# Reordered parts of an attention and mixture-of-experts kernel: router chain, second products, pair 2 and the last projection

## The chip, the cores and the metric

One Trainium2 chip, all 8 cores, each with one sequence of the batch. The metric is the device time of the slowest core in microseconds (us), the median of the runs.

## The reference

Per sequence x of 512 tokens by 128 channels:

```
y   = layernorm(x)
qkv = y @ W_qkv + b_qkv                         # 16 heads of 64
out = softmax(q k^T / 8) v                      # per head
x   = x + out @ W_out + b_out
z   = layernorm(x)
logits = z @ gate_w.T                           # 8 experts
top 2 of (logits + beta); c = sigmoid(logits) at these two, else 0
x   = x + sum_e c[e] * (silu(z G_e) * (z U_e)) D_e + the same with one shared expert, unweighted
```

Everything is float32 in and out. Matrix products are done in split form: each operand is a high part (rounded to the fp32r format, or f16 for probabilities and V) plus a low part (the rest), and a product is three matmuls: high*high, high*low, low*high.

## The kernel before

**Layout.** Eight pairs of heads, u = 0 to 7 ("units"), then the tail of the last pair, then nine experts n = 0 to 8, of which 0 is the shared one. Activations are held channels by tokens (128 x 512). TensorE (PE) multiplies; ScalarE (ACT) makes high parts by a copy and does exp and silu; VectorE (DVE) makes low parts, maxima, norms and products; GpSimd (POOL) makes low parts of probabilities, weights and hidden values; SyncE's queue (SP) issues all DMAs. There is no scheduler: each engine's program is one list written out by hand, and engines wait for each other by counting semaphores. So the order of calls in a list is the order of the work, and whatever stands behind a waiting instruction on its engine waits too.

**Unit 0 and pair 2.** For pair u, `pe_qk` writes q and k products to PSUM; `act_hi(u, s)` (L667) copies the high part with s = 0 for q and 1 for k, `dve_lo(u, s)` (L735) makes the low part from the same bank and the high part. V comes in chunks: `pe_v(i)`, `act_vh(i)` (L676), `dve_vl(i)` (L742). `put(sp, u, h)` (L866 to L870) moves the parts of a pair to where the scores read them: it waits for q's low and k's high part, and ahead of its fourth DMA for k's low part. At the end of unit 0 VectorE does lo(2,0), lo(2,1), vl(2) and the normalisation of head 0 of pair 0 (`dve_norm_head`, L769 and L772); ScalarE does hi(2,0), hi(2,1), vh(2), then the exponentials of unit 1. TensorE's unit 1 begins, behind scores(1,0), with `pe_max_early`: it waits for both high parts of pair 2, that normalisation and vl(2), then multiplies (L376) for the row maxima of pair 2 (VectorE, L750).

**Tail of attention.** GpSimd copies the last head pair's output to a high part `oT[:, 0]` (L1091, counts s_osp to 1) and makes the low part `oT[:, 1]` (L1093, s_osp 2). TensorE waits for s_osp 2, does the last projection in three matmuls, and transposes the normalised tokens: `ln_transpose(2)` is the first half of the tokens, `ln_transpose(3)` the second. Between them stand `keep_warm` transposes of the identity into a bank that nobody reads (L341). High parts of the transposed halves: half 2 by VectorE (`xT_high_vector`, L235), half 3 by ScalarE (`xT_high`, L231) behind a load of the silu table (L1259). Low parts: VectorE (`xT_low`, L239).

**Router and experts.** `logits(0)` and `logits(1)` are six small matmuls each, for two tiles of tokens each. ScalarE takes Tanh of them (L1262), then VectorE goes through the router chain in small steps (L1135 to L1156, the last two write the parts of c to `c_hl`). Then TensorE transposes c (L935), VectorE copies it (L1178), and `bcast(n)` (L895) spreads the row of one expert over the partitions. `router_steps` holds the step count that TensorE waits for.
`up(n)` is for each half k of the 256 hidden channels a gate (three matmuls, L186 to L188) and a value product; `down(n)` six matmuls (L944 to L946), three for each k. ScalarE: `silu(n,k)` (L1269), `h_high(n,k)` (L966). VectorE: for n of 1 and more `scaled(n,k)` (L1163, silu times c, waits for the broadcast), then `product(n,k)` (L1169, times the value). For experts 6 to 8 the low parts of weights are made in halves by VectorE behind the products of experts 1 to 6 (`late_low`, L273). GpSimd: `h_low(n,k)` (L972), which `down` waits for. On TensorE `down(n-1)` stands behind `up(n)`. gate(n+1,k) waits for silu(n,k), value(n+1,k) for product(n,k). The last expert is done in halves of tokens (L985, L991, L1191).

In this stage logits(1) stand behind gate(0,0) on TensorE, the transposes of c behind value(1,0), and bcast(1) behind gate(1,1); on VectorE product(0,0) and product(0,1) both stand behind the whole router chain.

## Time and profile before

| what | value |
|---|---|
| runs shown | 169.6, 170.63, 170.91 us; median 170.63 |
| the profiled execution's own time | 171.12 us |
| its span (slowest core, core 1) | 169.3 us |
| spans of the cores 0 to 7 | 167.3, 169.3, 169.3, 167.0, 167.3, 167.4, 167.3, 167.5 us |
| granted TensorE clock, core 1 | 1.000 |
| busy on core 1: TensorE, VectorE, ScalarE, GpSimd | 159.6, 119.5, 118.7, 117.0 us |

The profile is of one execution on its slowest core. Times count from the start of the span. A row of the view in order of time has start, busy time, engine, line and operation, destination and sources with the shape, and in brackets the idle time of the engine ahead of it and what ended it; "x2" is two instructions in a row, their time from first start to last end. A matmul's busy time includes its way through the pipeline, so the next one is issued before it ends. 1.000 of the granted clock is 2.4 GHz.

### The profile page before, as it was taken

The numbers are of one execution on the slowest core, as the hardware profiler recorded it, in microseconds if no ns is written. First come the engines' busy times: TensorE is split into PE (matmuls) and PEld (weight loads), VectorE is DVE, ScalarE is ACT, GpSimd is POOL, SyncE is SP. The second block draws the span as 40 slices with busy tenths as digits, with TensorE's granted clock in tenths as the row PEclk, the third lists the DMA queues.
The fourth block names the chain that finished last, engine by engine and source line by source line (L and its number), as shares of the span: only waits on it lengthen the run. The fifth ranks groups of instructions, "written<-read, shape, count | busy, mean of one in ns | idle before, by whom it ended". The sixth has DMA issues, their size and how long they took to land.

```text
span 169.3 us, 3694 instructions; the slowest of 8 cores (167.0 to 169.3 us)
## 1 busy us (share of the span) xinstructions
PE 159.6 (94%) x1414; PEld 121.7 (72%) x1414; DVE 119.5 (71%) x207; ACT 118.7 (70%) x167; POOL 117.0 (69%) x83
## 2 busy tenths in 40 slices
PE   6798999899999999999999899999897999999993
PEld 6575677678668578668667488977685877777762
DVE  6527776668768766976877936555846999899674
ACT  3447797799988998989979976982635556465570
POOL 5109995996898999997997559793404456666662
PEclk9999999999999999999999999999999999999999
DMA  6890396493495595793893996200000000000001
GB/s 73 244 306 1 73 217 180 90 214 72 119 227 127 140 208 128 183 206 81 207 217 71 226 220 183 100 0 6 0 0 2 0 0 4 0 0 0 0 0 62
DMA packets 7489, 17.72 MB, mean 105 GB/s; under 512 B 1272, under 2 KB 2096, under 8 KB 7472
## 3 DMA queue, kind: packets, MB, share of 16 engines
q1 hardware_dynamic: 7472, 17.49, 43.0%
q8 instruction: 11, 0.18, 0.4%
q14 instruction: 6, 0.05, 0.1%
HBM read 6.18 MB, written 0.26 MB: 38 GB/s over the span
## 4 chain that ended last, share of the span: by engine, by line
PE 72%; DVE 9%; ACT 5%; SPq 4%; DMA 4%; issue 3%; POOL 2%; DVEq 0%; ACTq 0%
PE scores L420 8%; PE scores L421 6%; PE scores L186 5%; PE scores L188 5%; PE scores L187 5%; PE ox_bank L186 4%; PE ox_bank L432 3%; PE ox_bank L944 3%; PE ox_bank L376 3%; PE ox_bank L433 3%; PE ox_bank L434 3%; PE ox_bank L187 2%; PE ox_bank L188 2%; DMA xn<-x 2%; PE ox_bank L945 2%
## 5 line engine op out<-in xcount | busy, mean ns | idle before, releaser
L711 POOL TENSOR_TENSOR prob<-e,prob 128x1024 f16<-128x1024 f32 x29 | 62.1, 2145 | 13.4 <-ACT prob L698 13.0
L697 ACT ACTIVATE e<-scores 128x1024 f32<-128x1024 f32 x31 | 31.8, 1025 | 8.4 <-PE scores L421 4.5
L972 POOL TENSOR_TENSOR qk<-prob,qk 128x512 fp32r<-128x512 f32 x16 | 20.7, 1294 | 22.5 <-ACT qk L966 22.5
L698 ACT ACTIVATE prob<-scores 128x1024 f16<-128x1024 f32 x31 | 31.8, 1025 | 0.0
L420 PE MATMUL scores<-qk 128*128 128x512 f32 (+1 forms) x64 | 25.4, 405 | 0.2 <-DMA qk<-m_row 0.2
L421 PE MATMUL scores<-qk 65*128 65x512 f32 (+1 forms) x64 | 23.1, 369 | 0.0
L432 PE MATMUL ox_bank<-v_hl,prob 128*128 128x65 f16 x224 | 22.8, 193 | 0.2 <-DVE mx L750 0.2
L433 PE MATMUL ox_bank<-v_hl,prob 128*128 128x64 f16 x224 | 22.7, 195 | 0.0
L434 PE MATMUL ox_bank<-v_hl,prob 128*128 128x65 f16 x224 | 22.6, 192 | 0.0
L432 PEld LDWEIGHTS ox_bank<-v_hl,prob 128*128 128x128 f16 x224 | 20.5, 96 | 2.6 <-DVE mx L750 1.5
L750 DVE TENSOR_REDUCE mx<-ox_bank 128x2 f32<-128x1024 f32 x14 | 17.2, 1225 | 5.5 <-PE ox_bank L376 5.0
L433 PEld LDWEIGHTS ox_bank<-v_hl,prob 128*128 128x128 f16 x224 | 20.7, 97 | 0.1
L434 PEld LDWEIGHTS ox_bank<-v_hl,prob 128*128 128x128 f16 x224 | 20.8, 99 | 0.0
L1269 ACT ACTIVATE e<-scores 128x512 f32<-128x512 f32 x18 | 10.8, 598 | 12.6 <-PE scores L188 12.6
L750 DVE TENSOR_REDUCE mx<-qk_bank 128x2 f32<-128x1024 f32 x14 | 17.1, 1220 | 2.6 <-PE qk_bank L376 2.6
L420 PEld LDWEIGHTS scores<-qk 128*128 128x128 f32 x64 | 12.1, 189 | 6.6 <-issue 5.4
L186 PE MATMUL scores<-xT,w_exp 128*128 128x512 f32 x36 | 14.5, 402 | 0.8 <-DVE prob L1169 0.8
L188 PE MATMUL scores<-xT,w_exp 128*128 128x512 f32 x36 | 14.1, 391 | 0.0
L187 PE MATMUL scores<-xT,w_exp 128*128 128x512 f32 x36 | 14.1, 391 | 0.0
L1163 DVE TENSOR_TENSOR e<-qk_bank,e 128x512 f32<-128x512 f32 x16 | 11.0, 686 | 3.9 <-ACT e L1269 3.0
L421 PEld LDWEIGHTS scores<-qk 65*128 65x128 f32 x64 | 12.2, 190 | 1.2
L1169 DVE TENSOR_TENSOR prob<-scores,e 128x512 f32<-128x512 f32 x17 | 11.7, 691 | 1.4
(220 smaller groups left out, 386.0 us busy)
## 6 DMA issues: line engine op xcount, KB each, us to landing
qk<-nat SPq DMA_DIRECT2D x14, 384.0 KB, 4.0
qk<-nat SPq DMA_DIRECT2D x42, 128.0 KB, 3.9
raw<-experts SPq DMA_DIRECT2D x9, 384.0 KB, 3.6
raw<-wv SPq DMA_DIRECT2D x1, 512.0 KB, 6.2
raw<-wqk SPq DMA_DIRECT2D x1, 512.0 KB, 7.8
raw<-wo SPq DMA_DIRECT2D x1, 512.0 KB, 8.6
xn<-x SPq DMA_DIRECT2D x2, 128.0 KB, 3.2
raw<-wqk SPq DMA_DIRECT2D x1, 256.0 KB, 6.7
```

The source lines that it names most:

```text
L186: pe.matmul(out_ap, sta_hi, mov_hi, start=start, stop=False)
L187: pe.matmul(out_ap, sta_hi, mov_lo, start=False, stop=False)
L188: return pe.matmul(out_ap, sta_lo, mov_hi, start=False, stop=stop)
L420: pe.matmul(dst, k1[:, u % 2, h, ts], q1[:, u % 2, h, qs], start=True, stop=False)
L421: last = pe.matmul(dst, k2[0:R, u % 2, h, ts], q2[0:R, u % 2, h, qs], start=False, stop=True)
L432: pe.matmul(dst, hi, v[:, 0:HD + 1], start=(t == 0), stop=False)
L433: pe.matmul(dst[:, 0:HD], hi, v[:, HD + 1:], start=False, stop=False)
L434: last = pe.matmul(dst, lo, v[:, 0:HD + 1], start=False, stop=(t == KT - 1))
L697: act.activation(e32[:, i % 2, :], s_bank[i % 2][:, :], ACT.Exp, scale=SCALE)
L698: act.activation(prob_at(u, i, 0), by_tile(u, s_bank[i % 2][:, :]), ACT.Exp, scale=SCALE).then_inc(s_exp, 1)
L711: eng.tensor_tensor(prob_at(u, i, 1), by_tile(u, e32[:, i % 2, :]), prob_at(u, i, 0), ALU.subtract).then_inc(lows, 1)
L750: dve.reduce_max(out, max_pair(u, j)[:, :].rearrange("p (b k) -> p b k", b=2), AX.X).then_inc(s_mx, 1)
```

## The change

1. Unit 0: VectorE does lo(2,0), vl(2), the normalisation, and then lo(2,1); ScalarE does hi(2,0), vh(2), hi(2,1).
2. Last projection: TensorE does the two matmuls that need only the high part as soon as that is there, then seven keep-warm transposes, `ln_transpose(2)`, the matmul with the low part, `ln_transpose(3)` and three keep-warm transposes (before 5, 2 and 6). ScalarE makes the high part of half 2, ahead of its table load, and VectorE that of half 3, behind the low part of half 2.
3. Router: `up_first` puts logits(1) between the two halves of gate(0,0). product(0,0) moves into the router chain, behind the maxima. The end of the chain counts a semaphore of its own, s_rw; TensorE's transposes of c wait for it and stand behind gate(1,1), and GpSimd waits for it ahead of its first `h_low`. bcast(1) moves behind all of up(1).
4. Experts: ScalarE does h_high(n-1,1) ahead of silu(n,0) for n of 2 and more.

```diff
--- before.py
+++ after.py
@@ -169,7 +169,7 @@
         s_er = sems(" ".join(f"raw_expert{i}" for i in range(RAW_SLOTS)))
         s_eh, s_el, s_ev = sems("expert_hi expert_lo expert_lo_vector")
         s_gs, s_lg, s_rt, s_sg, s_cz = sems("gate_split logits route_step route_exp c_zeros")
-        s_ct, s_cx = sems("c_transposed c_by_expert")
+        s_rw, s_ct, s_cx = sems("router_weights c_transposed c_by_expert")
         s_oc, s_osp = sems("o_by_channels o_split")
         m_cb = sem("c_bcast")
         m_g, m_u, m_silu, m_sc, m_h, m_hh, m_hl, m_hv, m_dn = sems("g_done u_done silu scaled h_done h_hi h_lo h_lo_vector down_done")
@@ -231,11 +231,11 @@
             act.activation(xT_hi[:, HALF[g % 2]], xT_bank[g][:, 0:H], ACT.Copy).then_inc(s_xh, 1)
 
         def xT_high_vector(dve):
-            dve.wait_ge(s_tr, 3)
-            dve.tensor_copy(xT_hi[:, HALF[0]], xT_bank[2][:, 0:H]).then_inc(s_xv, 1)
+            dve.wait_ge(s_tr, 4)
+            dve.tensor_copy(xT_hi[:, HALF[1]], xT_bank[3][:, 0:H]).then_inc(s_xv, 1)
 
         def xT_low(dve, g):
-            dve.wait_ge(s_xv, 1) if g == 2 else dve.wait_ge(s_xh, min(g, 2) + 1)
+            dve.wait_ge(s_xv, 1) if g == 3 else dve.wait_ge(s_xh, g + 1)
             dve.tensor_tensor(xT_lo[:, HALF[g % 2]], xT_bank[g][:, 0:H],
                               xT_hi[:, HALF[g % 2]].bitcast(F32), ALU.subtract).then_inc(s_xl, 1)
 
@@ -648,13 +648,15 @@
             pe_tail_ot(pe, 1)
             pe_tail_x2(pe, 0)
             pe_tail_x2(pe, 1)
-            keep_warm(pe, quarter[2], 5)
+            pe.wait_ge(s_osp, 1)
+            pe.matmul(x_bank[:, :], wo[:, LAST, 0], oT[:, 0], start=True, stop=False)
+            pe.matmul(x_bank[:, :], wo[:, LAST, 1], oT[:, 0], start=False, stop=False)
+            keep_warm(pe, quarter[2], 7)
+            ln_transpose(pe, 2)
             pe.wait_ge(s_osp, 2)
-            split3(pe, x_bank[:, :], wo[:, LAST, 0], wo[:, LAST, 1], oT[:, 0], oT[:, 1], stop=False)
-            ln_transpose(pe, 2)
-            keep_warm(pe, quarter[2], 2)
+            pe.matmul(x_bank[:, :], wo[:, LAST, 0], oT[:, 1], start=False, stop=False)
             ln_transpose(pe, 3)
-            keep_warm(pe, quarter[2], 6)
+            keep_warm(pe, quarter[2], 3)
 
 
         def act_hi(act, u, s):
@@ -681,8 +683,6 @@
             if u < LAST:
                 return prob[:, part, h, HT * half:HT * (half + 1), :]
             return prob[:, part, h, :, HALF[half]]
-
-        router_steps = []
 
         def by_tile(u, t):
             return t.rearrange("p (t q) -> p t q", t=HT if u < LAST else KT)
@@ -800,10 +800,10 @@
             dve_vl(dve, 1)
             dve.wait_ge(s_ql, 2)
             dve.wait_ge(s_kl, 2)
-            for s in range(2):
-                dve_lo(dve, 2, s)
+            dve_lo(dve, 2, 0)
             dve_vl(dve, 2)
             dve_norm_head(dve, 0, 0)
+            dve_lo(dve, 2, 1)
 
         def dve_unit(dve, u):
 
@@ -851,9 +851,9 @@
                 ln_aggr(dve, 2 + j)
             for j in range(2):
                 ln_norm(dve, 2 + j)
+            xT_low(dve, 2)
             xT_high_vector(dve)
-            for j in range(2):
-                xT_low(dve, 2 + j)
+            xT_low(dve, 3)
 
 
         def put(sp, u, h):
@@ -922,19 +922,26 @@
                 return
             for k in range(MT):
                 up_gate(pe, n, k).then_inc(m_g, 1)
-                if k == 0 and n == 0:
-                    logits(pe, 1).then_inc(s_lg, 1)
                 if k == 1 and n == 1:
-                    bcast(pe, 1)
-                up_value(pe, n, k).then_inc(m_u, 1)
-                if k == 0 and n == 1:
-
-                    pe.wait_ge(s_rt, router_steps[0])
+
+                    pe.wait_ge(s_rw, 1)
                     pe.wait_ge(s_cz, 1)
                     for t in range(KT):
                         last = pe.transpose(ct_bank[:, t * P:(t + 1) * P],
                                             c_pad[:, t].bitcast(F32), ident[:, :])
                     last.then_inc(s_ct, 1)
+                up_value(pe, n, k).then_inc(m_u, 1)
+
+        def up_first(pe):
+
+            wait_split(pe, 0)
+            up_gate(pe, 0, 0, HALF[0])
+            pe.wait_ge(s_xl, 4)
+            logits(pe, 1).then_inc(s_lg, 1)
+            up_gate(pe, 0, 0, HALF[1]).then_inc(m_g, 1)
+            up_value(pe, 0, 0).then_inc(m_u, 1)
+            up_gate(pe, 0, 1).then_inc(m_g, 1)
+            up_value(pe, 0, 1).then_inc(m_u, 1)
 
         def down_half(pe, n, k, bank, cols, start, stop):
 
@@ -1091,6 +1098,7 @@
                 pool.tensor_copy(oT[:, 0], o_chan).then_inc(s_osp, 1)
                 pool.wait_ge(s_osp, 1)
                 pool.tensor_tensor(oT[:, 1], o_chan, oT[:, 0].bitcast(F32), ALU.subtract).then_inc(s_osp, 1)
+                pool.wait_ge(s_rw, 1)
                 for n in range(NEXP - 1):
                     for k in range(MT):
                         h_low(pool, n, k)
@@ -1130,6 +1138,18 @@
                 def by_expert(t):
                     return t.unsqueeze(1).to_broadcast([P, KT, NE])
 
+                def scaled(n, k):
+                    dve.wait_ge(m_silu, MT * n + k + 1)
+                    dve.wait_ge(m_cb, n)
+                    wait(dve, m_h, MT * (n - 1) + k + 1 if n > 1 else 0)
+                    dve.tensor_tensor(sc[:, k], c_bank[n % 2], sl[:, k], ALU.mult).then_inc(m_sc, 1)
+
+                def product(n, k):
+                    dve.wait_ge(m_u, MT * n + k + 1)
+                    dve.wait_ge(m_sc, MT * (n - 1) + k + 1) if n > 0 else dve.wait_ge(m_silu, k + 1)
+                    wait_h_low(dve, n - 2, k)
+                    dve.tensor_tensor(hf[:, n % 2, k], u_bank[k], (sc if n > 0 else sl)[:, k], ALU.mult).then_inc(m_h, 1)
+
                 dve.wait_ge(s_gs, 3)
                 dve.wait_ge(s_sg, 1)
                 n = step(dve.tensor_tensor(zb, lg_bank, by_expert(gate[:, NE:]), ALU.add))
@@ -1137,6 +1157,7 @@
                 for t in range(KT):
                     n = step(dve.max(top[:, t, :], zb[:, t, :]))
                 dve.wait_ge(s_rt, n)
+                product(0, 0)
                 for t in range(KT):
                     n = step(dve.max_index(idx[:, t, :], top[:, t, :], zb[:, t, :]))
                 half = step(dve.tensor_scalar(cw, sig, 0.5, 0.5, ALU.mult, ALU.add))
@@ -1153,27 +1174,13 @@
                 dve.wait_ge(s_cz, 1)
                 n = step(dve.tensor_copy(c_hl[:, :, 0, :], cw))
                 dve.wait_ge(s_rt, n)
-                n = step(dve.tensor_tensor(c_hl[:, :, 1, :], cw, c_hl[:, :, 0, :].bitcast(F32), ALU.subtract))
-                router_steps.append(n)
-
-                def scaled(n, k):
-                    dve.wait_ge(m_silu, MT * n + k + 1)
-                    dve.wait_ge(m_cb, n)
-                    wait(dve, m_h, MT * (n - 1) + k + 1 if n > 1 else 0)
-                    dve.tensor_tensor(sc[:, k], c_bank[n % 2], sl[:, k], ALU.mult).then_inc(m_sc, 1)
-
-                def product(n, k):
-                    dve.wait_ge(m_u, MT * n + k + 1)
-                    dve.wait_ge(m_sc, MT * (n - 1) + k + 1) if n > 0 else dve.wait_ge(m_silu, k + 1)
-                    wait_h_low(dve, n - 2, k)
-                    dve.tensor_tensor(hf[:, n % 2, k], u_bank[k], (sc if n > 0 else sl)[:, k], ALU.mult).then_inc(m_h, 1)
+                dve.tensor_tensor(c_hl[:, :, 1, :], cw, c_hl[:, :, 0, :].bitcast(F32), ALU.subtract).then_inc(s_rw, 1)
 
                 def late_low(i):
                     part = slice(i % 2 * (WE // 2), (i % 2 + 1) * (WE // 2))
                     expert_lo(dve, LATE[i // 2], part).then_inc(s_ev, 1)
 
-                for k in range(MT):
-                    product(0, k)
+                product(0, 1)
                 dve.wait_ge(s_ct, 1)
                 dve.tensor_copy(cT, ct_bank).then_inc(s_cx, 1)
                 for n in range(1, NEXP):
@@ -1227,9 +1234,9 @@
                 for i in range(2):
                     act_vh(act, i)
                 act_exp(act, 0, 3)
-                for s in range(2):
-                    act_hi(act, 2, s)
+                act_hi(act, 2, 0)
                 act_vh(act, 2)
+                act_hi(act, 2, 1)
                 act_exp(act, 1, 0)
                 for u in range(1, LAST):
                     act_exp(act, u, 1)
@@ -1256,8 +1263,8 @@
                     act_oc(act, j)
                 for j in range(2):
                     ln_rstd(act, 2 + j)
+                xT_high(act, 2)
                 act.preload_act_table_set("silu_and_others")
-                xT_high(act, 3)
                 act.wait_ge(s_lg, 1)
                 act.activation(sig, lg_bank, ACT.Tanh, scale=0.5).then_inc(s_sg, 1)
                 def silu(n, k):
@@ -1272,8 +1279,11 @@
                     silu(0, k)
                 h_high(act, 0, 0)
                 for n in range(1, NEXP):
+                    if n > 1:
+                        h_high(act, n - 1, 1)
                     silu(n, 0)
-                    h_high(act, n - 1, 1)
+                    if n == 1:
+                        h_high(act, n - 1, 1)
                     silu(n, 1)
                     if n % 2 == 1 and n <= 2 * len(LATE):
                         expert_hi(act, LATE[n // 2])
@@ -1302,10 +1312,9 @@
                 pe.wait_ge(s_gs, 3)
                 pe.wait_ge(s_xl, 3)
                 logits(pe, 0)
-                pe.wait_ge(s_xl, 4)
-                up(pe, 0)
-
+                up_first(pe)
                 up(pe, 1)
+                bcast(pe, 1)
                 down(pe, 0)
                 bcast(pe, 2)
                 for n in range(2, NEXP):
```

## Rows read from the trace of the kernel before

**Rows 1.** In order of time, VectorE of core 1, end of unit 0

```profile
30.25 1.41 DVE L735 SCALAR_TENSOR_TENSOR nat<-qk_bank,first_s,nat 128x512 fp32r<-128x512 f32 x2 [1.57 <-ACT nat L667]
...
31.58 0.68 DVE L742 TENSOR_TENSOR v_hl<-ox_bank,v_hl 128x512 f16<-128x512 f32 x1
...
32.39 0.43 DVE L772 TENSOR_TENSOR o_sb<-ox_bank,rec 128x256 f32<-128x256 f32 x1
```

**Rows 2.** The same view, TensorE, start of unit 1

```profile
33.06 0.50 PE L376 MATMUL ox_bank<-nat 64*128 64x512 f32 x2 [0.68 <-DVE o_sb L772]
```

**Rows 3.** The same view, TensorE, last projection to experts

```profile
120.42 0.49 PE L186 MATMUL ox_bank<-oT,wo_s 128*128 128x512 f32 x1 [0.76 <-POOL oT L1093]
...
121.43 0.38 PE L341 MATMUL scores<-ident 128*128 128x128 f32 x2
...
121.87 0.82 PE L341 MATMUL scores<-ident 128*128 128x128 f32 x6
...
122.66 0.24 PE L186 MATMUL qk_bank<-gsp,xT 128*128 128x8 f32 x1
...
124.67 0.48 PE L186 MATMUL scores<-xT,w_exp 128*128 128x512 f32 x1
...
128.46 0.50 PE L186 MATMUL scores<-xT,w_exp 128*128 128x512 f32 x1 [0.76 <-DVE prob L1169]
...
130.73 0.47 PE L895 MATMUL qk_bank<-nat 128*128 128x512 f32 x1 [0.17 <-DVE nat L1178]
...
137.79 0.39 PE L186 MATMUL scores<-xT,w_exp 128*128 128x512 f32 x1
...
160.17 0.40 PE L186 MATMUL scores<-xT,w_exp 128*128 128x512 f32 x1
```

**Rows 4.** The same view, VectorE, tail, router and expert 1

```profile
120.53 0.73 DVE L220 TENSOR_SCALAR xn<-scores,mv,rstd 128x128 f32<-128x128 f32 x2
...
122.09 0.42 DVE L239 TENSOR_TENSOR xT<-scores,xT 128x256 fp32r<-128x256 f32 x1
...
125.15 0.19 DVE L1135 TENSOR_TENSOR route<-qk_bank,first_s 128x32 f32<-128x32 f32 x1 [2.24 <-ACT route L1262]
...
125.78 0.09 DVE L1141 MATCH_VALUE_LOAD idx<-route 128x8 f32 x1
...
127.72 1.28 DVE L1169 TENSOR_TENSOR prob<-scores,e 128x512 f32<-128x512 f32 x2
...
133.50 0.69 DVE L1169 TENSOR_TENSOR prob<-scores,e 128x512 f32<-128x512 f32 x1
```

**Rows 5.** Waits by pair, 121 to 168 us: total us, times, longest

```profile
PEld ox_bank L944 <- POOL qk L972: 1.9, 7, 0.3
```

**Rows 6.** In order of time, ScalarE, units 0 and 1, table load

```profile
29.43 1.27 ACT L667 ACTIVATE nat<-qk_bank,first_s 128x512 fp32r<-128x512 f32 x2
...
34.75 1.02 ACT L697 ACTIVATE e<-scores 128x1024 f32<-128x1024 f32 x1 [0.39 <-PE scores L421]
...
120.51 1.28 ACT L1259 ACT_TABLE_LOAD   x1
```

**Rows 7.** The same view, GpSimd, last output

```profile
118.41 0.61 POOL L1091 CAST oT<-raw 128x512 fp32r<-128x512 f32 x1 [2.78 <-ACT raw L724]
```

**Rows 8.** The same view, GpSimd and VectorE where they meet

```profile
81.17 1.85 POOL L273 TENSOR_TENSOR w_exp<-raw,w_exp 128x768 fp32r<-128x768 f32 x1
...
103.02 1.43 DVE L711 TENSOR_TENSOR prob<-e,prob 128x1024 f16<-128x1024 f32 x1
...
103.33 4.62 POOL L273 TENSOR_TENSOR w_exp<-raw,w_exp 128x768 fp32r<-128x768 f32 x2
...
135.40 1.30 POOL L972 TENSOR_TENSOR qk<-prob,qk 128x512 fp32r<-128x512 f32 x1 [0.57 <-ACT qk L966]
...
141.98 1.30 POOL L972 TENSOR_TENSOR qk<-prob,qk 128x512 fp32r<-128x512 f32 x1 [0.81 <-ACT qk L966]
...
142.08 1.62 DVE L273 TENSOR_TENSOR w_exp<-raw,w_exp 128x384 fp32r<-128x384 f32 x1
```

## Prediction

> **What bounds the kernel now.** The profiled execution took 171.12 us, 1.8 us of it around the slowest core's span of 169.3 us (core 1); the median of the runs shown is 170.63. I read the chain of waits first, then each engine in order of time in the two places that the edits touch, and then the waits by pair for the last 47 us. The reader is to see four things.
>
> In unit 0 the chain goes through VectorE: both low parts of pair 2 (1.41 us for two), the low part of V chunk 2, the normalisation of head 0; TensorE idles 0.68 us until that has ended at 32.81 [rows 1, 2].
> In the last projection TensorE idles 0.76 us for GpSimd's low part of the last output, while normalised tiles wait behind it [rows 3, 4].
> In the router stage experts 0 and 1 stall: 0.76 us until product(0,0), which VectorE can only begin once the router chain is through at 127.72, and then until the broadcast of c at 130.73 [rows 3, 4].
> From 137.79 TensorE is the bound: 19 matmuls of 0.23 us make 4.35, yet five experts take 22.38 us (137.79 to 160.17), 4.48 each, because the second half of each `down` is released by a GpSimd low part just as it is due, and then restarts: the first matmul behind a stall lasts 0.49 to 0.50 us instead of 0.39, and the next is issued 0.33 behind it instead of 0.23. The waits by pair show seven such [rows 3, 5].
>
> **Part 1, unit 0.** ScalarE does hi(2,0) at 29.43; two such copies take 1.27, a pitch of 0.57 [rows 6]. With vh(2) in second place this ends at 30.65 and hi(2,1) at 31.2. VectorE now does lo(2,0) 30.25 to 30.95, vl(2) from 30.9 with its pitch of 0.60, and the reciprocal at 31.5; the normalisation ends at 32.15 instead of 32.81, for one low part's pitch of 0.66 is gone from in front of it. So pe_max(2,0) starts at 32.39, not 33.06: **-0.67**. Late next is TensorE itself, which issues scores(1,0) until about 32.2 and so has no more than 0.2 left to give. What moves back: hi(2,1) by 0.5 and lo(2,1) to 32.75. SP's put(2) waits for the high part (31.2, so 0.2 later), and its last DMA for the low part, but the scores that read it are a whole unit away; pe_max_second(2) asks for lo(2,1) at 33.9. Those waits cost nothing; without their cover they would cost the same 0.2.
> Not everything shifts by 0.67: exp(1,0) waits for scores(1,0), which is not moved, and ScalarE had 0.39 us of idle ahead of exp(1,1), so that comes only about 0.5 earlier [rows 6]. I take -0.67, the row that TensorE waited for; the ends are 0 and -0.87 (with TensorE's 0.2), and -0.5 if ScalarE's shift rules.
>
> **Part 2, last projection.** GpSimd's high part ends at 119.02 [rows 7]. TensorE's two matmuls with it start at 119.08 and take 0.33 + 0.23; seven keep-warm transposes at 0.11 (six take 0.44 more than two [rows 3]) end at 120.41. ln_transpose(2) then waits only for its second tile, 120.54, and is issued until 120.71. The remaining matmul, whose low part is there since 120.36, takes 0.23, and ln_transpose(3) waits for its tiles until 121.26 [rows 4], issued until 121.42; now it is 121.87.
> The high parts swap engines. ScalarE's xT_high(2) runs 120.96 to 121.34 and the table load behind it (1.28, from 120.51 now [rows 6]) until 122.64, under the Tanh, which needs the logits at about 123.8; without that cover the load would cost its 0.85 of delay. VectorE: xT_low(2) ends at 121.80 instead of 122.51, the cast of half 3 at 122.2, xT_low(3) at 122.65. logits(0) start at 121.93 instead of 122.66 (0.15 behind their operand, as now): **-0.73**. Three half-width gate matmuls (0.12 each and 0.08 for the first) go in front of logits(1), which finish issuing at 123.60 instead of 124.67: **-1.07** for the router. The other three follow, so the columns are the same in all and the value part of expert 0, at 124.67 now, comes at 124.03.
>
> **Part 3, router and expert 1.** The router's first step moves from 125.15 to 124.08, its maxima end at 124.7. product(0,0) waits for the value part, 124.93, and ends at 125.61 instead of 128.4; standing in the router chain it eats most of the 1.07. The rest of the chain (125.78 to 127.72 now, 1.94 us) runs 125.54 to 127.5. product(0,1) ends at 128.17. The added wait of GpSimd on s_rw holds h_low(0,0) from 126.8 until 127.56; behind it on GpSimd is h_low(0,1), ready at 128.9 only, and TensorE asks for the first at 129.93. It costs nothing; the cover is 1 us.
> TensorE: no stall at value(1,0); gate(1,1) to 128.18, transposes of c, value(1,1) to 129.3. Now the transposes start three matmuls after 128.46, at 129.26, and the broadcast 1.47 us later. Without a restart that makes 129.62 for bcast(1), **-1.11**, and about 0.3 us of stall stays in front of it. down(0), bcast(2) and the twelve matmuls of up(2) bring TensorE to down(1)'s second half at 134.95.
> But VectorE's chain starts at the broadcast, so product(1,1) moves only by 1.13, its end from 134.19 to 133.06 [rows 4]. h_high(1,1) now goes first on ScalarE and ends at 133.73. late_low(0) on VectorE, with two inputs in SBUF, waits for GpSimd's h_low(1,0) until 133.70 and ends at 134.12; then h_low(1,1) runs to 135.42, its 1.30 [rows 8]. TensorE stalls 0.5 us. It starts up(3) 1.09 after h_low(1,1) ends (136.70 and 137.79 now): 136.51, **-1.28**.
>
> **Part 4, experts 2 to 8.** In expert 3 the late part starts right behind product(3,1), at 142.08; ScalarE's next silu has to wait for three matmuls of up(4), about 142.9. The high part, some 0.6, fits between. h_low(3,1) then starts when h_low(3,0) and the late part are through (143.28 + 0.42 = 143.70 [rows 8]) and ends at 145.0; TensorE asks fifteen matmuls after 137.79 and seven after those of down(2), near 145.6. So 0.6 of room. Each restart of 0.10 and 0.02 of waiting goes: 5 x 0.125 = **-0.62** to the start of up(8). The last stage hangs on GpSimd's three half low parts; I give it **-0.1**. Ends for this part: 0 and -1.0. silu(2,0) comes 1.2 later against TensorE, since h_high(1,1) waits ahead of it; behind it wait the products of expert 2, with over 1 us of room before TensorE wants their banks.
>
> **Sum**: -0.67 - 1.28 - 0.62 - 0.1 = -2.67, profiled 171.12 to 168.45. The median shown is 0.49 below the profiled execution; the same difference from 170.63 gives 168.0.
>
> **The port.** A VectorE operation with two SBUF inputs waits for the GpSimd operation under way: the late part of 142.08 took 1.62 and ended 0.42 after GpSimd's 143.28. Who goes first when both wait is seen once: VectorE's low part of 103.02 ended at 104.45, and the two GpSimd operations from 103.33 took 4.62 together, while one alone takes 1.85: GpSimd lost 0.9 [rows 8]. VectorE went first.
> The Trainium skill, page "SBUF — State Buffer", section "Who interferes with whom", says that the pair of ports is held for a whole instruction and that whoever issues first blocks the other fully. By that rule a VectorE operation that loses pays a full GpSimd instruction, as in rival 1; the trace agrees in that VectorE's 0.42 comes wholly behind GpSimd's 1.30.
>
> **Rivals.**
> 1. *GpSimd wins the port (slower).* With h_high(n,1) early, h_low(n,1) is queued right behind h_low(n,0), and the late part waits for both. VectorE's round is then its four operations of 0.69 with gaps 2.85, high part 0.7, h_low(n,1) 1.3, late part 0.45: 5.3 us against 4.48. Six experts have a late part: +4.9, less 0.67 and 1.28: +3.0, 173.6. It decides once the round exceeds 4.48. Against it: the row at 103.02. For it: one instance only, at another spacing.
> 2. *Unit 0's gain is swallowed* by ScalarE or GpSimd, whose first work in unit 1 does not move: -2.0, 168.6. Against: ScalarE idles for TensorE right there.
> 3. *VectorE and ScalarE stay late* after the broadcast, and each `down` still waits: part 4 gives nothing and part 3 only the broadcast's 1.1; with unit 0 that is -1.8, 168.9, and 169.5 if the stall grows by 0.1 an expert.
> 4. *The clock falls*, as 10 instead of 13 keep-warm transposes stand there. The granted clock of core 1 is 1.000 over the whole span (the table of times), the 2.4 GHz level, also across the idle 0.76, which goes. If it fell to 1.2 GHz for what is now 1.5 us of matmuls, these take 1.5 us more: 169.5.
>
> **How the numbers follow.** Forecast 0.68, rivals 1 to 4: 0.06, 0.10, 0.12, 0.04. A measurement here tells about 1% from no change, so "faster" means below 168.9. The forecast (with its own spread of about 0.8: the runs shown spread over 1.3) gives 0.62 of that, rival 2 0.07, rivals 3 and 4 0.05: faster 0.74; slower 0.06, rival 1; the rest 0.20. The range takes both bounds of parts 1 and 4: -0.87 - 1.8 (no stall of 0.5 at expert 1) - 1.0 and a little spread at the low end, 166.6; rivals 3 and 4 at the high end, 169.6.
>
> **What would show it.** Right: pe_max(2,0) 0.2 instead of 0.8 after the end of scores(1,0); keep-warm transposes where 0.76 idle was; 0.5 us of waiting at the second half of down(1); from up(3) to up(8) 4.35 each, late parts no longer than 1.7. Wrong: late parts of 2 us or more with TensorE idle in every `down` (rival 1), a granted clock under 0.9 (rival 4), or a wait in unit 1 of the size gained (rival 2).

## The result and the profile after

The changed kernel took 168.2 us (median of 167.56 to 168.32), the kernel before 170.3 us (169.6 to 170.91): ratio 0.987, 95% interval 0.982 to 0.992. The prediction was 168.0, range 166.6 to 169.6, faster (below 168.9) with a chance of 0.74. The profiled execution took 168.19 us with a span of 166.4 on core 6.

The times alone say little about the parts of the change. In both profiled executions the slowest core is one that fell behind at the very start: in the kernel before, core 1 writes its first row of maxima in unit 0 (L761) at 27.81 us, the median of the eight cores is 25.86; in the changed kernel core 6 does so at 27.73, the median is 25.67. There (core 6) VectorE waits for a tile of the input (on core 5 it has no such wait), and TensorE's first three products of the projection, at 8.95, 9.53 and 9.95, come 0.58 and 0.42 us apart, where later ones come 0.23 apart:

```profile
4.95 0.49 DVE L202 BATCH_NORM_STATS2 stats<-xn 128x6 f32<-128x128 f32 x2 [0.99 <-DMA xn<-x]
```

Such a late core moves the time of a run by up to 2 us whatever the kernel does later. So the times between marks of the trace, each as the median over the eight cores, tell more than the end to end time. The marks: that first row (L761), the first maximum of pair 2 (L750), the first normalisation statistics of the tail (L202), bcast(1), bcast(3) and bcast(8) on TensorE (L895), VectorE's last instruction. They are from one profiled execution of each kernel. Over all the kernels of this document, columns that an edit does not touch agree within 0.03 us, the long second one within 0.15.

| us, median of 8 cores | first row to max of pair 2 | to statistics | to bcast(1) | to bcast(3) | to bcast(8), 5 experts | to the end | first row to end |
|---|---|---|---|---|---|---|---|
| before | 5.86 | 84.59 | 12.42 | 6.84 | 22.39 | 7.20 | 139.32 |
| changed | 5.20 | 84.66 | 11.31 | 6.54 | 21.55 | 7.18 | 136.44 |
| difference | -0.66 | +0.07 | -1.11 | -0.30 | -0.84 | -0.02 | -2.88 |

Unit 0 has the first column, the last projection and the router the third, the experts the fourth and fifth, and each of these gains; the last stage hardly moves. The rows below are of core 6. In order of time, VectorE at the end of unit 0 (beside [rows 1]):

```profile
30.17 0.75 DVE L735 SCALAR_TENSOR_TENSOR nat<-qk_bank,first_s,nat 128x512 fp32r<-128x512 f32 x1 [1.57 <-ACT nat L669]
30.84 0.68 DVE L742 TENSOR_TENSOR v_hl<-ox_bank,v_hl 128x512 f16<-128x512 f32 x1
...
31.64 0.42 DVE L772 TENSOR_TENSOR o_sb<-ox_bank,rec 128x256 f32<-128x256 f32 x1
31.98 0.74 DVE L735 SCALAR_TENSOR_TENSOR nat<-qk_bank,first_s,nat 128x512 fp32r<-128x512 f32 x1
```

The second low part of pair 2 is now the last of the four. TensorE starts pe_max(2,0) at 32.32, 1.20 us after its scores(1,0) at 31.12; before, 33.06 against 31.19 [rows 2]. The same view of TensorE in the tail (beside [rows 3]):

```profile
118.37 0.50 PE L652 MATMUL ox_bank<-oT,wo_s 128*128 128x512 f32 x1
118.70 0.39 PE L653 MATMUL ox_bank<-oT,wo_s 128*128 128x512 f32 x1
118.94 0.93 PE L341 MATMUL scores<-ident 128*128 128x128 f32 x7
119.70 0.52 PE L226 MATMUL scores<-ident,xn 128*128 128x128 f32 x2
119.97 0.48 PE L657 MATMUL ox_bank<-oT,wo_s 128*128 128x512 f32 x1
120.29 0.65 PE L226 MATMUL ox_bank<-ident,xn 128*128 128x128 f32 x2
120.77 0.49 PE L341 MATMUL scores<-ident 128*128 128x128 f32 x3
121.24 0.24 PE L186 MATMUL qk_bank<-gsp,xT 128*128 128x8 f32 x1
...
123.37 0.40 PE L186 MATMUL scores<-xT,w_exp 128*128 128x512 f32 x1
...
126.10 0.39 PE L186 MATMUL scores<-xT,w_exp 128*128 128x512 f32 x1
...
128.94 0.47 PE L895 MATMUL qk_bank<-nat 128*128 128x512 f32 x1 [0.18 <-DVE nat L1185]
...
134.67 0.50 PE L951 MATMUL ox_bank<-qk,w_exp 128*128 128x512 f32 x1 [0.25 <-POOL qk L979]
...
135.71 0.39 PE L186 MATMUL scores<-xT,w_exp 128*128 128x512 f32 x1
```

The idle 0.76 in front of the last projection is gone, and so is the 0.76 in front of value(1,0), at 126.10. Of the idle time in front of bcast(1), 0.34 is left (about 0.3 forecast): due at 128.60, started at 128.94. At 134.67 is the wait in the second half of down(1) that the prediction named: due at 134.26, so 0.41 late. GpSimd (beside [rows 8]) and VectorE (beside [rows 4]):

```profile
127.02 2.56 POOL L979 TENSOR_TENSOR qk<-prob,qk 128x512 fp32r<-128x512 f32 x2 [7.34 <-DVE wv_s L1177]
131.75 2.87 POOL L979 TENSOR_TENSOR qk<-prob,qk 128x512 fp32r<-128x512 f32 x2 [2.18 <-ACT qk L973]
```

```profile
123.40 0.19 DVE L1155 TENSOR_TENSOR route<-qk_bank,first_s 128x32 f32<-128x32 f32 x1 [1.52 <-ACT route L1269]
...
124.32 0.69 DVE L1151 TENSOR_TENSOR prob<-scores,e 128x512 f32<-128x512 f32 x1 [0.32 <-PE scores L188]
124.93 0.08 DVE L1162 MATCH_VALUE_LOAD idx<-route 128x8 f32 x1
...
126.86 0.68 DVE L1151 TENSOR_TENSOR prob<-scores,e 128x512 f32<-128x512 f32 x1
...
131.71 0.69 DVE L1151 TENSOR_TENSOR prob<-scores,e 128x512 f32<-128x512 f32 x1
...
140.39 1.20 DVE L273 TENSOR_TENSOR w_exp<-raw,w_exp 128x384 fp32r<-128x384 f32 x1
...
148.60 1.59 DVE L273 TENSOR_TENSOR w_exp<-raw,w_exp 128x384 fp32r<-128x384 f32 x1
```

Two low parts of GpSimd back to back take 2.56 and 2.67 in the two pairs without a late part of VectorE, and 2.87 or 2.88 in the six pairs in which one goes in between. The late parts themselves last 1.14 to 1.59. Each ends 0.4 behind GpSimd's first operation, and GpSimd's second is through 1.2 behind the late part: VectorE goes first each time. But it had also asked first each time. On core 6 the late part is issued 0.7 to 1.2 us before h_low(n,0) ends, while the high part that h_low(n,1) needs is ready only within 0.04 of that end in five of the six pairs, and 0.43 ahead of it in the sixth. The waits by pair for 117 to 166 us (total, times, longest), beside [rows 5]:

```profile
PEld ox_bank L951 <- POOL qk L979: 0.7, 1, 0.7
```

Seven waits of TensorE for GpSimd have become one, and an expert takes 21.55 / 5 = 4.31 us.

The medians and ratios of the next section leave out one execution of e2 (171.63) and one of e5 (182.84), in which cores of one die show a lower granted clock over the whole span (0.95, and 0.83 to 0.84).

### The profile page after: what moved, and what is told of

Same layout as the page of the kernel before. It is cut to its first block, busy times and chain, and to the rows that moved or that the text cites. A ratio compares the mean times of both kernels' runs of the same rounds, so it can differ in the third digit from the quotient of the medians.

```text
span 166.4 us, 3694 instructions; the slowest of 8 cores (164.1 to 166.4 us)
## 1 busy us (share of the span) xinstructions
PE 158.6 (95%) x1414; PEld 122.2 (73%) x1414; DVE 119.1 (72%) x207; ACT 119.1 (72%) x167; POOL 118.4 (71%) x83
## 4 chain that ended last, share of the span: by engine, by line
PE 73%; DVE 8%; ACT 5%; SPq 4%; DMA 4%; issue 3%; POOL 2%; DVEq 0%; ACTq 0%
PE scores L420 8%; PE scores L421 6%; PE scores L188 5%; PE scores L186 5%; PE scores L187 5%; PE ox_bank L186 4%; PE ox_bank L432 3%; PE ox_bank L433 3%; PE ox_bank L434 3%; PE ox_bank L376 3%; PE ox_bank L187 2%; PE ox_bank L188 2%; DMA xn<-x 2%; PE qk_bank L376 2%; PE ox_bank L951 2%
## 5 line engine op out<-in xcount | busy, mean ns | idle before, releaser
L979 POOL TENSOR_TENSOR qk<-prob,qk 128x512 fp32r<-128x512 f32 x16 | 22.0, 1379 | 17.7 <-ACT qk L973 9.9
L750 DVE TENSOR_REDUCE mx<-ox_bank 128x2 f32<-128x1024 f32 x14 | 17.2, 1226 | 4.8 <-PE ox_bank L376 4.3
L750 DVE TENSOR_REDUCE mx<-qk_bank 128x2 f32<-128x1024 f32 x14 | 17.1, 1221 | 2.7 <-PE qk_bank L376 2.7
L973 ACT ACTIVATE qk<-prob 128x512 fp32r<-128x512 f32 x16 | 10.1, 630 | 8.8 <-DVE prob L1151 8.8
L186 PE MATMUL scores<-xT,w_exp 128*128 128x512 f32 (+1 forms) x37 | 14.4, 391 | 0.0
L188 PE MATMUL scores<-xT,w_exp 128*128 128x512 f32 (+1 forms) x37 | 14.2, 383 | 0.0
L187 PE MATMUL scores<-xT,w_exp 128*128 128x512 f32 (+1 forms) x37 | 14.2, 383 | 0.0
```

What stands on the lines that cost most here:

```text
L186: pe.matmul(out_ap, sta_hi, mov_hi, start=start, stop=False)
L187: pe.matmul(out_ap, sta_hi, mov_lo, start=False, stop=False)
L188: return pe.matmul(out_ap, sta_lo, mov_hi, start=False, stop=stop)
L750: dve.reduce_max(out, max_pair(u, j)[:, :].rearrange("p (b k) -> p b k", b=2), AX.X).then_inc(s_mx, 1)
```

## The experiments

All are made from the changed kernel but for e9 and e10, which build on e8. Two readings are given for each: the time (compared with the kernel before in the same session), and the marks. Since a late core moves the time by more than one part of the change is worth, the verdict on a part rests on the marks.

| | median us | ratio to before, 95% | row to max | statistics to bcast(1) | bcast(1) to (3) | per expert | bcast(8) to end | first row to end |
|---|---|---|---|---|---|---|---|---|
| changed | 168.2 | 0.987 (0.982-0.992) | 5.20 | 11.31 | 6.54 | 4.31 | 7.18 | 136.44 |
| e1 | 168.62 | 0.986 (0.980-0.992) | 5.86 | 11.31 | 6.53 | 4.31 | 7.19 | 137.04 |
| e2 | 168.72 | 0.984 (0.978-0.989) | 5.20 | 12.05 | 6.53 | 4.31 | 7.19 | 137.16 |
| e3 | 168.58 | 0.986 (0.981-0.991) | 5.20 | 11.32 | 6.54 | 4.48 | 7.19 | 137.26 |
| e4 | 168.41 | 0.984 (0.980-0.988) | 5.20 | 11.89 | 6.53 | 4.31 | 7.19 | 137.00 |
| e5 | 167.67 | 0.986 (0.979-0.992) | 5.20 | 12.06 | 6.53 | 4.31 | 7.19 | 137.25 |
| e6 | 174.87 | 1.026 (1.021-1.032) | 5.20 | 11.31 | 6.35 | 5.39 | 9.11 | 143.62 |
| e7 | 169.78 | 0.996 (0.991-1.000) | 5.20 | 12.94 | 6.53 | 4.31 | 7.19 | 138.02 |
| e8 | 167.98 | 0.983 (0.978-0.988) | 5.20 | 11.31 | 6.35 | 4.31 | 7.19 | 136.29 |
| e9 | 167.34 | 0.983 (0.978-0.987) | 5.20 | 11.31 | 6.00 | 4.40 | 7.19 | 136.41 |
| e10 | 167.7 | 0.982 (0.977-0.986) | 5.20 | 11.23 | 5.91 | 4.41 | 7.19 | 136.18 |
| e11 | 168.92 | 0.990 (0.984-0.995) | 5.20 | 12.91 | 6.53 | 4.31 | 7.19 | 137.84 |
| e12 | 167.36 | 0.984 (0.979-0.990) | 5.20 | 11.31 | 6.53 | 4.31 | 7.19 | 136.37 |

**e1: unit 0 as before.**

```diff
             dve_lo(dve, 2, 0)
-            dve_vl(dve, 2)
-            dve_norm_head(dve, 0, 0)
             dve_lo(dve, 2, 1)
+            dve_vl(dve, 2)
+            dve_norm_head(dve, 0, 0)
...
                 act_hi(act, 2, 0)
-                act_vh(act, 2)
                 act_hi(act, 2, 1)
+                act_vh(act, 2)
```

> The changed kernel with unit 0 as before (both parts of pair 2 ahead of V chunk 2 and the normalisation, on VectorE and ScalarE). My theory: TensorE waits again for the normalisation, pe_max(2,0) comes 0.7 us later after scores(1,0), and all behind it shifts: +0.7 us against the changed kernel (168.2), so 168.9 and 1.5 under the kernel before. Rival (the gain is swallowed in unit 1): no more than +0.2 us at the end, with a wait of that size in unit 1 of the changed kernel.

The first column goes back to 5.86 and no other column moves by over 0.06; +0.60 to the end. The idle time of TensorE is back, 1.87 us from scores(1,0) to pe_max(2,0) (core 2, in order of time):

```profile
32.67 0.50 PE L376 MATMUL ox_bank<-nat 64*128 64x512 f32 x2 [0.67 <-DVE o_sb L772]
```

So the gain of unit 0 reaches the end through seven more units; it is not swallowed. The time (168.62, against 168.2) goes the same way but within its noise.

**e2: last projection and high parts as before.** TensorE waits for s_osp 2 and does the three matmuls together, keep-warm 5, 2 and 6; ScalarE makes the high part of half 3 behind the table load, VectorE that of half 2.

```diff
-            pe.wait_ge(s_osp, 1)
-            pe.matmul(x_bank[:, :], wo[:, LAST, 0], oT[:, 0], start=True, stop=False)
-            pe.matmul(x_bank[:, :], wo[:, LAST, 1], oT[:, 0], start=False, stop=False)
-            keep_warm(pe, quarter[2], 7)
+            keep_warm(pe, quarter[2], 5)
+            pe.wait_ge(s_osp, 2)
+            split3(pe, x_bank[:, :], wo[:, LAST, 0], wo[:, LAST, 1], oT[:, 0], oT[:, 1], stop=False)
             ln_transpose(pe, 2)
-            pe.wait_ge(s_osp, 2)
-            pe.matmul(x_bank[:, :], wo[:, LAST, 0], oT[:, 1], start=False, stop=False)
+            keep_warm(pe, quarter[2], 2)
             ln_transpose(pe, 3)
-            keep_warm(pe, quarter[2], 3)
+            keep_warm(pe, quarter[2], 6)
...
-                xT_high(act, 2)
                 act.preload_act_table_set("silu_and_others")
+                xT_high(act, 3)
```

> The changed kernel with the last projection and the high parts of the transposed tokens as before; router and experts stay as changed. My theory: TensorE idles 0.76 us again for GpSimd's low part, logits(0) start 0.7 us later, and that reaches the end: +0.7 us. Rival (the router's own chain has slack, since product(0,0) in it waits for TensorE anyway): +0.3 us or less.

bcast(1) comes 0.74 later (12.05 against 11.31), and so does the end, +0.72. The rival asked whether the router chain has slack. That would not help here: the logits come later, and with them both the chain (its first step 6.50 instead of 5.78 behind the statistics, 0.72 later) and TensorE's matmuls. The run puts all of part 2 back at once; what the early matmuls and the exchanged high parts are worth each is not separated. The idle row is the one of before (core 5):

```profile
119.86 0.50 PE L186 MATMUL ox_bank<-oT,wo_s 128*128 128x512 f32 x1 [0.76 <-POOL oT L1098]
```

**e3: high part (n-1,1) behind silu(n,0) again.**

```diff
-                    if n > 1:
-                        h_high(act, n - 1, 1)
                     silu(n, 0)
-                    if n == 1:
-                        h_high(act, n - 1, 1)
+                    h_high(act, n - 1, 1)
```

> The changed kernel with h_high(n-1,1) behind silu(n,0) again for every n. My theory: from up(3) on each expert takes 4.45 us again instead of 4.31, six of them, and expert 1 is no different (product(1,1) is what it waits for): +0.7 to +0.8 us. Rival (with the earlier broadcast there is enough room either way): +0.2 us or less, experts at 4.31. The GpSimd low parts n,1 should end just as TensorE asks for them, under 0.1 us apart.

An expert takes 4.48 us again, bcast(1) to bcast(3) stays at 6.54, and the end is 0.82 later. The waits by pair (core 1) have the seven waits back, of which the longest is the one in down(1):

```profile
PEld ox_bank L951 <- POOL qk L979: 2.3, 7, 0.7
```

**e4: GpSimd without its wait on s_rw.**

```diff
-                pool.wait_ge(s_rw, 1)
```

> The changed kernel without GpSimd's wait on s_rw, so h_low(0,0) starts as soon as h_high(0,0) is there (126.1 us of core 6 instead of 127.0). My theory: it holds the port while the router chain's last small steps with two SBUF inputs run (the mask product at 126.3 and the last subtraction), which then end about 1 us later, at 127.9 instead of 126.9; product(0,1), the transposes of c and the broadcast follow: +0.6 to +1.0 us. Rival (steps of 32 elements slip in, no lock): 0, and h_low(0,0) ends 0.9 us earlier for nothing.

In order of time on core 5, GpSimd's h_low(0,0) and VectorE's mask product (32 elements a partition) behind it:

```profile
126.06 1.29 POOL L979 TENSOR_TENSOR qk<-prob,qk 128x512 fp32r<-128x512 f32 x1 [6.47 <-ACT qk L973]
```

```profile
125.98 0.19 DVE L1169 TENSOR_TENSOR route<-both 128x32 f32<-128x32 f32 x1
126.21 1.19 DVE L1171 TENSOR_TENSOR route<-route 128x32 f32<-128x32 f32 x1
127.44 0.18 DVE L1174 CAST wv_s<-route 128x32 fp32r<-128x32 f32 x1
127.65 0.19 DVE L1176 TENSOR_TENSOR wv_s<-route,wv_s 128x32 fp32r<-128x32 f32 x1
```

A step of 0.19 us lasts 1.19 and ends at 127.40, 0.05 behind GpSimd's 127.35. The router chain ends 1.0 later, bcast(1) 0.58, the end 0.56, just under what was expected. So the chain had about 0.4 us of slack against TensorE's line of matmuls, and the rest went through. The Trainium skill, page "SBUF — State Buffer", section "Who interferes with whom", has a VectorE instruction with two SBUF inputs contend with a GpSimd instruction that reads SBUF, and the loser block for the whole of it. By that rule the step waits out GpSimd's instruction, and the trace agrees: it ends right behind that. The step at 125.98, also with two inputs, began 0.08 ahead of GpSimd and kept its 0.19; no step with one SBUF input ran beside GpSimd here, so what such a step would do is not shown.

**e5: product(0,0) behind the router chain.**

```diff
                 dve.wait_ge(s_rt, n)
-                product(0, 0)
...
+                product(0, 0)
                 product(0, 1)
```

> The changed kernel with product(0,0) behind the router chain again. My theory: the chain ends 0.8 us earlier (about 126.1 of core 6 instead of 126.9), but product(0,0) ends only near 126.8, so value(1,0) waits 0.7 us, gate(1,1), the transposes of c and the broadcast come 0.8 us later: +0.7 to +0.8 us at the end. Rival (the router chain is what bounds the broadcast): the earlier chain gains, and the end is 0.3 us or more earlier.

The chain ends 0.88 earlier (8.43 behind the statistics instead of 9.31), and bcast(1) is nevertheless 0.75 later, the end 0.81. TensorE on core 6 shows why:

```profile
125.96 0.39 PE L188 MATMUL scores<-xT,w_exp 128*128 128x512 f32 x1
126.80 0.50 PE L186 MATMUL scores<-xT,w_exp 128*128 128x512 f32 x1 [0.46 <-DVE prob L1151]
```

It waits for product(0,0) at value(1,0), and everything behind, the transposes of c among it, stands in line. So in the changed kernel it is TensorE's line, not the router chain, that bounds the broadcast.

**e6: VectorE loses the port.**

```diff
                     if n <= 2 * len(LATE):
+                        wait_h_low(dve, n, 1)
                         late_low(n - 1)
```

> The changed kernel with VectorE made to wait for h_low(n,1) ahead of each late low part, as if GpSimd won the port each time (rival 1 of the prediction, forced). My theory of the price: VectorE's round becomes 5.2 to 5.3 us for experts 1 to 6, TensorE waits for it in each down, and the end comes 4 to 5.5 us later than in the changed kernel, that is later than before the change by 2 to 3. Rival (the room in the experts absorbs it): under 1 us.

Rival 1 of the prediction, forced. An expert takes 5.39 us and the last stage 1.9 more: +7.2 us against the changed kernel, +4.3 against the kernel before (ratio 1.026). Two rows of the late part on core 7, one expert apart:

```profile
140.33 0.56 DVE L273 TENSOR_TENSOR w_exp<-raw,w_exp 128x384 fp32r<-128x384 f32 x1 [2.07 <-POOL qk L979]
...
145.72 0.56 DVE L273 TENSOR_TENSOR w_exp<-raw,w_exp 128x384 fp32r<-128x384 f32 x1 [2.07 <-POOL qk L979]
```

The round of 5.3 was right; the total was not, since the expectation took off room that isn't there: every round is longer than TensorE's 4.31, so each one's excess adds up, and experts 7 and 8 pay for expert 6's as well (the last stage's 1.93). The edit sets the order by a semaphore; that the port would ever give GpSimd the first turn is not shown by it.

**e7, e12 and e11: keep-warm transposes left out.** They compute nothing that is read. e7 leaves out all ten, e12 only the seven in front of `ln_transpose(2)`, e11 only the three in front of the logits.

```diff
-            keep_warm(pe, quarter[2], 7)
...
-            keep_warm(pe, quarter[2], 3)
```

> The changed kernel without the ten keep-warm transposes in the last projection. Theory: TensorE idles 0.8 and 0.4 us there instead, the granted clock stays at 0.99 to 1.00 and the time is the same within 0.2 us. Rival (the transposes hold the clock): granted clock below 0.9 in the slice behind, the logits and expert 0 at twice the pitch, +1 us or more.

> The changed kernel without the seven keep-warm transposes only (the ones in front of ln_transpose(2)). Theory A: the seven hold the clock, so it falls to 0.5 on most cores, +1 us or more. Theory B: the three are enough, 1.0 throughout and the time unchanged.

> The changed kernel without the last three keep-warm transposes only (the ones between ln_transpose(3) and the logits). Without all ten the granted clock fell to 0.5 for 4 to 5 us of the router stage on most cores, +1.6 us. Theory A (the seven are enough): clock 1.0 in all windows between the last projection and expert 1, time as the changed kernel. Theory B (the idle right ahead of the logits decides): the clock falls as without all ten, +1 us or more.

e7 and e11 come to bcast(1) 1.6 us later, e12 does not at all; for e7 this is the rival, not the theory. Busy times by stretch of 2 us with the granted clock (third column from the end), e11 on core 6, then e12 on core 0:

```profile
121.00:123.00 2.00, 1.69 (x16) 1.68 (x15) 0.96 (x3) 1.05 (x1) 0.00 (x0) 1.00 0.00 0
123.00:125.00 2.00, 2.00 (x8) 1.72 (x8) 0.56 (x5) 0.80 (x2) 0.00 (x0) 0.54 0.00 0
125.00:127.00 2.00, 2.00 (x7) 1.62 (x6) 1.67 (x12) 0.48 (x1) 0.00 (x0) 0.61 0.00 0
127.00:129.00 2.00, 2.00 (x11) 1.64 (x10) 1.38 (x6) 1.63 (x4) 1.00 (x1) 1.00 0.00 0
```

```profile
117.00:119.00 2.00, 1.53 (x6) 0.74 (x6) 1.97 (x8) 1.19 (x5) 1.21 (x1) 1.00 0.00 0
119.00:121.00 2.00, 2.00 (x16) 1.67 (x15) 1.27 (x4) 1.46 (x2) 0.00 (x0) 1.00 0.00 0
121.00:123.00 2.00, 2.00 (x15) 1.83 (x14) 0.70 (x6) 0.80 (x2) 0.00 (x0) 1.00 0.00 0
```

In e11 the clock falls to the 1.2 GHz level for about 3 us around the end of the logits, on five of eight cores. These come to bcast(1) 1.6 us later, the other three not at all (11.31 behind the statistics). In e7 it falls on seven; two of them are 3.2 us late. In e12 it stays at 2.4 GHz on all eight, although TensorE idles 0.47 us there ahead of `ln_transpose(2)` (core 0):

```profile
118.11 0.65 PE L226 MATMUL scores<-ident,xn 128*128 128x128 f32 x2 [0.47 <-DVE xn L220]
```

What TensorE did before it fell, e11 on core 6:

```profile
120.40 0.65 PE L226 MATMUL ox_bank<-ident,xn 128*128 128x128 f32 x2
121.35 0.24 PE L186 MATMUL qk_bank<-gsp,xT 128*128 128x8 f32 x1 [0.31 <-DVE xT L239]
```

and then twelve matmuls of 8 columns with three of 256 between them. So theory B holds for both runs: with the three transposes ahead of the logits the clock stays up through the router's small matmuls on all eight cores; the seven are not needed for it.

**e8: expert 6's weights on ScalarE and GpSimd while they idle.**

```diff
-        LATE = range(EARLY, NEXP)
+        LATE = range(EARLY + 1, NEXP)
...
                 act.preload_act_table_set("silu_and_others")
+                expert_hi(act, EARLY)
...
-                    if n <= 2 * len(LATE):
-                        late_low(n - 1)
+                    if 2 <= n <= 2 * len(LATE) + 1:
+                        late_low(n - 2)
...
+                expert_lo(pool, EARLY).then_inc(s_el, 1)
                 pool.wait_ge(s_rw, 1)
```

> A further version: the high part of expert 6's weights right behind the table load on ScalarE and its low part on GpSimd while both idle for the router; VectorE's late parts are then four, behind experts 2 to 5, and none behind expert 1. My theory: h_low(1,1) no longer stands behind a late part and starts 0.4 us earlier, TensorE's stall of about 0.4 us in down(1) falls to under 0.1: -0.3 to -0.4 us against the changed kernel. GpSimd's 1.85 us operation must be through before the router steps with two SBUF inputs (125.8 on core 6); if it is not, the router comes later and it is +0.5 us or more (rival).

Only half of what was expected: bcast(1) to bcast(3) 6.35, -0.19, and -0.15 to the end. GpSimd (core 7) does h_low(1,0) and h_low(1,1) back to back, and that, not the late part alone, makes TensorE wait:

```profile
121.33 1.84 POOL L273 TENSOR_TENSOR w_exp<-raw,w_exp 128x768 fp32r<-128x768 f32 x1 [3.19 <-ACT w_exp L269]
...
130.21 2.69 POOL L979 TENSOR_TENSOR qk<-prob,qk 128x512 fp32r<-128x512 f32 x2 [2.18 <-ACT qk L973]
```

```profile
132.49 0.39 PE L953 MATMUL ox_bank<-qk,w_exp 128*128 128x512 f32 x1
132.95 0.50 PE L951 MATMUL ox_bank<-qk,w_exp 128*128 128x512 f32 x1
```

**e9: h_low(1,1) on VectorE, on top of e8.**

```diff
+                    if n == 1:
+                        dve.wait_ge(m_hl, MT + 1)
+                        h_low(dve, 1, 1)
```

> The further version (expert 6's low part on GpSimd) with h_low(1,1) on VectorE, which idles there. In the version before it, GpSimd did h_low(1,0) and h_low(1,1) back to back (130.21 to 132.90 of core 7), and TensorE, due at 132.72, waited for the second. My theory: VectorE starts when h_low(1,0) is through and needs 0.55 us, so TensorE finds both: the second half of down(1) follows without a wait or restart, -0.3 us against e8, two broadcasts (1 to 3) 6.05 us apart instead of 6.35. Rival: VectorE is held by GpSimd longer than that, or its next scaled product comes late enough to make another expert wait: no gain.

bcast(1) to bcast(3) falls to 6.00, as expected, with no wait in down(1). But five experts take 22.02 instead of 21.57, and the end is where e8's is, within 0.12. The rival holds: the wait has moved to down(2), where the first late part now stands between GpSimd's two (core 7):

```profile
136.60 0.39 PE L953 MATMUL ox_bank<-qk,w_exp 128*128 128x512 f32 x1
137.19 0.50 PE L951 MATMUL ox_bank<-qk,w_exp 128*128 128x512 f32 x1 [0.20 <-POOL qk L979]
```

**e10: transposes of c ahead of gate(1,1), on top of e9.** In `up(1)` the gate product of the second half stands behind the transposes.

```diff
+                if not (k == 1 and n == 1):
+                    up_gate(pe, n, k).then_inc(m_g, 1)
...
                     last.then_inc(s_ct, 1)
+                    up_gate(pe, n, k).then_inc(m_g, 1)
```

> The same with the transposes of c ahead of gate(1,1) on TensorE. They then wait some 0.2 us for the router's last step, but the cast of c and the broadcast come from behind, so TensorE does not idle 0.34 us ahead of bcast(1): -0.1 to -0.15 us against e9. Rival: the wait at the transposes, with its restart, costs as much as it saves: 0 or +0.1.

0.08 less to bcast(1) and 0.09 less to bcast(3), -0.17 in the two stages that it touches. First row to end it is 136.18, -0.23 against e9 and -0.26 against the changed kernel, of which 0.06 to 0.07 lies in the attention stage, which no edit touches. As a time (167.7, ratio 0.982) this can't be told from the changed kernel. From the statistics to the end it takes 46.38, e8 46.42, the changed kernel 46.58: e10 and e8 can't be told apart. Moving the late parts of e9 one expert further back, which should free down(2), was not tried.

## Why the prediction was right

**Unit 0**: -0.67 forecast, -0.66 measured, and e1 has +0.66 at that mark. The bound of 0.5, that ScalarE's shift would rule, did not come about. Its exp(1,1) does come only 0.51 earlier against scores(1,0) (3.05 us behind them, before 3.56), but at V chunk 3 ScalarE waited for TensorE anyway, and that wait takes the rest up (ScalarE in order of time, before on core 1, then changed on core 6):

```profile
40.52 0.61 ACT L676 ACTIVATE v_hl<-ox_bank 128x512 f16<-128x512 f32 x1 [0.32 <-PE ox_bank L188]
```

```profile
39.75 0.61 ACT L678 ACTIVATE v_hl<-ox_bank 128x512 f16<-128x512 f32 x1
```

**Last projection and broadcast**: -1.11 forecast for bcast(1), -1.11 measured; -1.07 forecast for the router's first step, -1.06 measured (6.84 to 5.78 behind the statistics). e2 and e5 probe it: without the last projection's reordering 0.74 of it goes, without product(0,0) in the chain 0.75. They overlap, since bcast(1) has two conditions, TensorE's line of matmuls and the router chain, and each edit serves the first. The prediction had the chain end only 0.2 us earlier (0.18 measured) and took the gain from TensorE's line; e5 bears that out.

**The added wait on s_rw**: forecast at nothing, with 1 us of cover, and it costs nothing: TensorE starts down(0) at 129.25, 0.9 after h_low(0,0) ends, and its second half at 129.95, 0.4 after h_low(0,1). e4 shows that it is not idle caution, as without it the time to bcast(1) grows by 0.58. The prediction did not price this case, in which the wait is not there.

**Expert 1**: -0.17 forecast from bcast(1) to up(3), -0.30 measured between bcast(1) and bcast(3). A stall of 0.5 us was forecast in down(1), 0.41 is there, since h_low(1,1) ends 5.68 behind bcast(1) instead of 5.80.

**Experts 2 to 8**: the mechanism was right, the size was off. The term was 5 x 0.125 = 0.62, measured 0.84, 0.17 an expert. The prediction counted a restart of 0.10 and 0.02 of waiting, and put the rest of 4.48 down to 19 matmuls at 0.23. Without any restart 19 matmuls take 4.31, that is 0.227 each: the 0.23 of the kernel before was rounded up and held a part of the restart's aftermath (matmuls behind one come at 0.23 to 0.24). The last stage's -0.1 was -0.02. Both together: -0.72 forecast, -0.86 measured; e3 gives +0.85 for the same edit between bcast(3) and bcast(8), +0.82 to the end. The room of 0.6 us forecast in expert 3 is there: h_low(3,1) ends at 142.76, and TensorE takes it at 143.42.

**Sum**: -2.67 forecast, -2.88 between the marks, -2.9 between the two profiled executions, and -2.1 between the medians, whose spread is that of the late cores. That the forecast time, 168.0, lies within 0.2 of the measured one is in part luck: the parts came out 0.2 larger than forecast, and the difference of the medians, from 170.3 and not 170.63, 0.6 smaller.

**The rivals**: rival 1 (GpSimd wins) did not occur. VectorE goes first where it has asked first, and it always had: its late part follows product(n,1) directly, while h_low(n,1) needs ScalarE's copy of 0.63 us in between. Who would win if GpSimd had asked first is not shown by these runs; in the row at 103.02, too, VectorE began ahead of GpSimd's 103.33. Its price was put too low, +3.0 against +4.3 in e6. Rival 2 falls with e1, rival 3 with the 4.31 us an expert. Rival 4 did not occur with ten keep-warm transposes, but its mechanism is real: with seven of the ten (e11) it costs 1.6 us on the cores that it meets, about what it was priced at (1.5).

## What to carry to other kernels

Where two engines wait for one another in a ring, ask of each instruction in line whether its successor or its neighbour's next consumer is due first; here four reorderings without one instruction more gave 2.9 us. Price a stall by what the engine does without it (4.31 for 19 matmuls), not by the wait's own row, which leaves out the slower matmuls behind the restart. Before moving a small VectorE step beside GpSimd work, look whether both its inputs are in SBUF: one step of 0.19 us lasted 1.0 longer. And where parts of 0.7 us are to be judged in a program on eight cores, compare marks within the cores, not the end.

## What the hardware showed that was not expected

Three transposes of 0.11 us that compute nothing save 1.6 us on five of eight cores. Without them (e11) TensorE comes to the router's 8-column matmuls out of an idle time of 0.31, and on these cores the granted clock falls to 1.2 GHz for about 3 us, matmuls of 512 columns going from 0.23 to 0.43 us apart. An idle time of 0.47, some 1.7 us ahead of the logits (e12), does nothing of the kind. Why the one place and not the other is not settled by these runs, and the idle time alone does not decide it: three cores of e11 and one of e7 went through the same instructions at 2.4 GHz.
